# A reordered opening and a last group taken by pairs of tiles, in a gated long-convolution attention with a routed feed-forward layer

**Profile.** How to read it: one execution, slowest core, us unless ns; L and a number is a source line. 1 busy time by engine, 2 the same in 40 slices (tenths; PEclk the granted TensorE clock), 3 DMA queues, 4 the chain that set the end, 5 groups by cost and what they waited for, 6 DMA issues and landing times.

```text
span 412.9 us, 6491 instructions
## 1 busy us (share of the span) xinstructions
PE 370.7 (90%) x1888; PEld 298.0 (72%) x1888; DVE 209.3 (51%) x654; ACT 128.8 (31%) x390; POOL 275.0 (67%) x304
## 2 busy tenths in 40 slices
PE   0799999899899888899999999999999999999920
PEld 0689999799799665567777777777777767777720
DVE  5598687987997816323333333333333323333364
ACT  2144133233223345233333333333333333333200
POOL 5988798778774200467877778777777778887410
PEclk9999999999999957899999999999999999999985
DMA  7999996001001001159999999999999995555579
GB/s 268 390 366 330 276 280 196 1 0 65 1 2 66 1 0 64 54 140 296 259 249 241 259 274 255 266 245 264 267 249 223 267 230 93 98 86 70 110 230 332
DMA packets 45361, 75.96 MB, mean 184 GB/s; under 512 B 4912, under 2 KB 27952, under 8 KB 45200
## 3 DMA queue, kind: packets, MB, share of 16 engines
q1 hardware_dynamic: 33040, 56.68, 43.2%
q0 software_dynamic: 12288, 18.88, 24.5%
HBM read 57.81 MB, written 17.73 MB: 183 GB/s over the span
## 4 chain that ended last, share of the span: by engine, by line
PE 74%; DVE 10%; DMA 8%; issue 2%; POOL 2%; ACT 1%; SPq 0%; POOLq 0%; DVEq 0%; ACTq 0%
PE bank L950 25%; PE bank L973 18%; PE bank L873 6%; DMA routed_sum<-prod,slot_token 5%; PE bank L960 4%; PE bank L858 4%; PE bank L859 4%; PE bank L860 4%; PE bank L983 3%; DVE rank_hot L535 2%; DVE prod L432 2%; PE bank L907 2%; DMA kv<-routed_sum 2%; DVE st L411 1%; PE bank L931 1%
## 5 line engine op out<-in xcount | busy, mean ns | idle before, releaser
L388 POOL DMA_INDIRECT routed_sum<-prod,slot_token x64 | 101.4, 1585 | 36.6 <-issue 15.5
L378 POOL DMA_INDIRECT qT<-token_rows,slot_token x64 | 67.9, 1060 | 38.5 <-DVE slot_token L666 19.3
L950 PE MATMUL bank<-w_sb,xn 128*128 128x352 f32 x256 | 86.5, 460 | 1.3 <-DVE he L561 0.8
L561 DVE TENSOR_TENSOR he<-ge,bank 128x176 f32<-128x176 f32 x93 | 31.4, 337 | 102.6 <-ACT ge L759 102.6
L759 ACT ACTIVATE ge<-bank 128x176 f32<-128x176 f32 x93 | 29.5, 317 | 148.0 <-PE bank L950 148.0
L328 POOL TENSOR_TENSOR kv<-kT 128x256 f32<-128x256 f32 (+1 forms) x128 | 64.7, 534 | 10.9 <-PE bank L860 10.7
L973 PE MATMUL bank<-wb_sb,xn 96*128 96x256 f32 x256 | 65.9, 379 | 0.0
L950 PEld LDWEIGHTS bank<-w_sb,xn 128*128 128x128 f32 x256 | 48.3, 190 | 18.9 <-issue 2.0
L432 DVE TENSOR_TENSOR prod<-bank,qT 128x128 f32<-128x128 f32 (+1 forms) x192 | 50.6, 323 | 13.5 <-PE bank L860 13.4
L572 DVE TENSOR_SCALAR prod<-bank,qT 128x256 f32<-128x256 f32 x64 | 31.0, 484 | 35.2 <-PE bank L973 31.5
L973 PEld LDWEIGHTS bank<-wb_sb,xn 96*128 96x128 f32 x256 | 43.5, 190 | 3.5
(11 more groups left out here) (102 smaller groups left out, 449.6 us busy)
## 6 DMA issues: line engine op xcount, KB each, us to landing
w_sb<-in_wa SPq DMA_DIRECT2D x64, 352.0 KB, 5.1
wb_sb<-in_wb SPq DMA_DIRECT2D x64, 192.0 KB, 5.2
routed_sum<-blank SPq DMA_DIRECT2D x2, 2176.0 KB, 20.7
token_rows<-rows SPq DMA_DIRECT2D x16, 160.0 KB, 1.9
T<-in_taps SPq DMA_DIRECT2D x4, 512.0 KB, 7.2
T<-routed_sum SPq DMA_DIRECT2D x4, 512.0 KB, 4.9
X<-in_x SPq DMA_DIRECT2D x1, 1536.0 KB, 12.4
kT<-in_ctx SPq DMA_DIRECT2D x1, 1536.0 KB, 15.5
```

Of the source, the lines that this page charges most:

```text
L378: pool.indirect_dma_start(out=xe[:, s, :], out_offset=None, in_=xf_dram, in_offset=bass.IndirectOffsetOnAxis(ap=slot_token[:, e:e + 1], ax ...
L388: pool.indirect_dma_start(out=acc_dram[i], out_offset=bass.IndirectOffsetOnAxis(ap=slot_token[:, e:e + 1], axis=0), in_=ye[:, e % YE_R, :] ...
L950: last = pe.matmul(HH[i % 2][:, 0:2 * FI], lhsT=xeT[:, e % 2, k, :] if routed else xfT(e // 2, k), rhs=w_sb[:, e % WR, k * 2 * FI:(k + 1) ...
```

**Old kernel.**

- median of 3 runs: 416.21 us (414.82 to 416.88)
- profiled execution, its own time: 415.03 us
- its span in the profile: 412.9 us
- mean granted TensorE clock: 0.962
- TensorE matmul busy: 370.7 us, 90%
- TensorE weight load busy: 298.0 us, 72%
- VectorE busy: 209.3 us, 51%
- ScalarE busy: 128.8 us, 31%
- GpSimd busy: 275.0 us, 67%

**Reference program.**

```python
x = x + xattn(ctx, ctx, layernorm(x), ssm_kernel, D, 8)
#   kv = einsum('bhil,bhjl->bijhl', k, v); y = causal_conv(kv, ssm_kernel)
#   out = einsum('bijhl,bhil->bjhl', y + kv * D, q)
x = x + ffn(layernorm(x), ...)
#   scores = softmax(xf @ gate_w.T); gate_vals, idx = top_k(scores, 6)
#   buf[expert, pos] = token, pos = running count of the expert's choices
#   h = silu(xe @ w1[e]) * (xe @ w3[e]); ye = h @ w2[e]
#   out = sum over the 6 of gate * ye  +  (silu(xf @ sw1) * (xf @ sw3)) @ sw2
```

**Patch.** Opening: rank_no is made ahead of the first norm's scale on GpSimd, the other constants behind heads 17 and 20. The 16 diagonals D * anti are made by ScalarE, 8 ahead of the first norm and 8 behind it, and no longer by one VectorE instruction. TensorE convolves head 0 ahead of the first transposes of q, and VectorE adds the fourth quarter of the diagonals after head 3. The norm, transposes and copies of q of groups 1 to 3 move to later heads.

Last group: VectorE adds the halves of the last chunk (three heads, then one); sum, copy, transposes, residual, norm, logits and maximum go by pairs of tiles. On TensorE, ScalarE and VectorE the router's steps stand ahead of several projections of the shared expert. The logits of the last group lie in the banks of the transposes.

```diff
+STATS_AT = (3, 4, 8, 9, 17, 18)
+SCALE_AT = (9, 14, 23)
+NORM_AT = (12, 21)
+Q_AT = (11, 15, 23)
...
+        OL = (bank[3][:, 0:P], bank[6][:, 0:P])
...
+        def logit(g, j):
+            if g < GROUPS - 1:
+                return bank[6][:, j * E:(j + 1) * E]
+            return TR[j // 2][:, (j % 2) * E:(j % 2 + 1) * E]
...
             def scale1(g):
...
+                if g == 0:
+                    return
                 pool.wait_ge(ln1_rstd, g + 1)
...
+            numbers(rank_no, 1, 0)
             scale1(0)
...
-                if n == 0:
+                if n == H + 1:
                     more_constants()
+                if n == H + 4:
+                    numbers(expert_no, -1, E)
...
-                if n in (8, 9, 10):
-                    scale1(n - 7)
+                if n in SCALE_AT:
+                    scale1(SCALE_AT.index(n) + 1)
...
             hidden(0)
-            scale2(GROUPS - 1)
+            scale2(GROUPS - 1, B - GB, B - 2)
+            scale2(GROUPS, B - 2, B)
             hidden(1)
...
+            def fold_last(heads, used):
+                dve.wait_ge(y_used, used)
+                half = HD // 2
+                src = prod[:, (CHUNKS - 1) % 2, half:HD, :, heads, :].rearrange("p i a h j -> p i a (h j)")
+                dst = prod[:, (CHUNKS - 1) % 2, 0:half, :, heads, :].rearrange("p i a h j -> p i a (h j)")
+                dve.tensor_tensor(dst, dst, src, ALU.add).then_inc(last_half, 1)
...
-            dve.tensor_tensor(dtap, anti[:, :].unsqueeze(1).to_broadcast([P, H, P]),
-                              dsk[:, :].unsqueeze(2).to_broadcast([P, H, P]), ALU.mult).then_inc(s_dmul, 1)
...
+            dve.wait_ge(ln1_rstd, 1)
+            dve.tensor_tensor(nmr1[:, 0:GB], nm1[:, 0:GB], rs1[:, 0:GB], ALU.mult).then_inc(ln1_scale, 1)
+            add_diagonal(0)
+            add_diagonal(1)
+            add_diagonal(2)
             for n in range(NH):
+                if n == 3:
+                    add_diagonal(3)
+                    dve.wait_ge(s_tready, H // 4)
...
+                if n == NH - 2:
+                    fold_last(slice(0, CH - 1), NH - 1)
+                if n == NH - 1:
+                    fold_last(slice(CH - 1, CH), NH)
                 between(n)
             g, t = GROUPS - 1, B - GB
             decode(g - 1)
             onehots(t - 4)
             gated_first(0)
-            onehots(t - 3)
             for j in range(GB):
                 x2(t + j)
                 stats2(t + j)
-            moments2(g)
+                if j % 2:
+                    moments2(t + j - 1, t + j + 1)
             gated_first(1)
+            onehots(t - 3)
             onehots(t - 2)
+            largest(g, (0,))
             finish(0)
+            largest(g, (1,))
             onehots(t - 1)
+            best(g)
+            choose(g)
             gated_first(2)
             finish(1)
-            largest(g)
-            best(g)
-            choose(g)
-            hidden(3)
-            finish(2)
             keys_of(g)
...
+            hidden(3)
+            finish(2)
+            hidden(4)
+            finish(3)
...
+            def diagonal(h):
+                act.activation(dtap[:, h, :], anti[:, :], ACT.Identity, scale=dsk[:, h:h + 1]).then_inc(s_dmul, 1)
+
+            act.wait_ge(s_d, 16)
+            act.wait_ge(s_setup, 1)
+            for h in range(H // 2):
+                diagonal(h)
             norm1(0)
+            for h in range(H // 2, H):
+                diagonal(h)
             evac_q(0)
...
             tanh_first(0)
+            evac_last(0)
+            evac_last(1)
             hot(t - 4)
-            evac_o(CHUNKS - 1)
+            tanh_first(1)
             evac_hidden(0)
+            norm2(g, (0, 1))
+            evac_xf(g, 0)
+            norm2(g, (2, 3))
             hot(t - 3)
-            tanh_first(1)
-            norm2(g)
+            evac_xf(g, 1)
+            softmax(g, (0, 1))
+            hot(t - 2)
+            softmax(g, (2, 3))
             evac_hidden(1)
...
-            transpose_q(0)
             for n in range(NH):
                 g, d = divmod(n, H)
                 conv(n)
-                if n in (7, 11, 14):
-                    transpose_q((n - 4) // 3)
+                if n == 0:
+                    transpose_q(0)
+                if n in Q_AT:
+                    transpose_q(Q_AT.index(n) + 1)
...
             up(0)
-            sum_over_i(CHUNKS - 1)
+            last_sum(0)
+            last_sum(1)
+            pe.wait_ge(o_ready, CHUNKS)
+            pe.wait_ge(xfT_ready, 2 * g)
+            transpose_o_pair(g, 0)
+            pe.wait_ge(o_ready, CHUNKS + 1)
+            transpose_o_pair(g, 1)
+            up(1)
+            hidden_in(0)
+            up(2)
+            down(0)
             table(t - 4)
-            hidden_in(0)
-            transpose_o(g)
-            up(1)
-            down(0)
+            transpose_xf(g, 0)
+            logits(g, 0)
+            transpose_xf(g, 1)
             table(t - 3)
-            up(2)
+            logits(g, 1)
             hidden_in(1)
-            transpose_xf(g, 0)
-            transpose_xf(g, 1)
             table(t - 2)
             down(1)
+            up(3)
+            ranks(g)
+            hidden_in(2)
             table(t - 1)
-            logits(g)
-            hidden_in(2)
             down(2)
-            up(3)
             up(4)
-            ranks(g)
-            hidden_in(3)
-            down(3)
             table(t)
             table(t + 1)
             table(t + 2)
             table(t + 3)
+            hidden_in(3)
+            down(3)
             up(5)
```

More of the change, by code:

```diff
@@ L300, in _, with numbers @@
                                base=0, pattern=[[-1, P]], channel_multiplier=1).then_inc(s_setup, 1)
+            def numbers(to, step, first):
+                pool.iota(to[:, :, :], pattern=[[step, to.shape[1]], [0, TOPK]], base=first, channel_multiplier=0,
+                          allow_small_or_imprecise_dtypes=True).then_inc(s_setup, 1)
             def more_constants():
@@ L446, in stats2, with moments2 @@
                 dve.bn_stats(st2[:, t, :], X[:, t, :]).then_inc(ln2_stat, 1)
-            def moments2(g):
-                for t in range(GB * g, GB * g + GB):
+            def moments2(a, b):
+                for t in range(a, b):
                     dve.wait_ge(ln2_stat, t + 1)
                     dve.bn_aggr(mv2[:, t, :], st2[:, t, :]).then_inc(ln2_aggr, 1)
-                tiles = slice(GB * g, GB * g + GB)
-                dve.wait_ge(ln2_aggr, GB * g + GB)
+                tiles = slice(a, b)
+                dve.wait_ge(ln2_aggr, b)
@@ L469, in best, with largest @@
-            def best(g):
-                dve.wait_ge(ex_ready, GB * g + GB)
+            def largest(g, pairs=(0, 1)):
+                for pair in pairs:
+                    dve.wait_ge(logit_done, 2 * g + pair + 1 if g == GROUPS - 1 else 2 * g + 2)
+                    if g:
+                        dve.wait_ge(negm_ready, 2 * g - 1)
+                    for j in (2 * pair, 2 * pair + 1):
+                        last = dve.max(top[:, j, :], logit(g, j))
+                    last.then_inc(top_done, 1)
+                for pair in pairs:
+                    dve.wait_ge(top_done, 2 * g + pair + 1)
+                    if g:
+                        dve.wait_ge(ex_ready, GB * g)
+                    dve.tensor_scalar(negm[:, 2 * pair:2 * pair + 2], top[:, 2 * pair:2 * pair + 2, 0], -1.0, None,
+                                      ALU.mult).then_inc(negm_ready, 1)
@@ L471, in best @@
+            def best(g):
+                for j in range(GB):
+                    dve.wait_ge(ex_ready, GB * g + j + 1)
+                    if g and j == 0:
+                        dve.wait_ge(replaced, g)
+                    last = dve.max(top8[:, j, :], ex[:, j, :])
+                last.then_inc(best_done, 1)
                 if g:
                     dve.wait_ge(score_ready, GB * g)
-                    dve.wait_ge(replaced, g)
                 dve.reciprocal(rsum[:, :], exsum[:, :]).then_inc(rsum_ready, 1)
-                for j in range(GB):
-                    last = dve.max(top8[:, j, :], ex[:, j, :])
@@ L702, in evac_q, with evac_last @@
                                    TR[lb][:, :], ACT.Copy).then_inc(q_ready, 1)
+            def evac_last(pair):
+                act.wait_ge(osum_done, CHUNKS + pair)
+                w = CH * HD
+                tiles = o[:, :, :].rearrange("p (l t) c -> p l t c", l=LB)
+                act.activation(tiles[:, :, 2 * pair:2 * pair + 2, P - w:P],
+                               OL[pair].rearrange("p (l t w) -> p l t w", l=LB, t=2), ACT.Copy).then_inc(o_ready, 1)
             def evac_o(c):
@@ L710, in evac_o, with norm2 @@
                                ).then_inc(o_ready, 1)
-            def norm2(g):
-                act.wait_ge(ln2_scale, g + 1)
-                for j in range(GB):
+            def norm2(g, tiles=range(GB)):
```

(55 more changed lines are left out.)

98 lines of the change are left out of this document (38 added, 60 removed).

**After the run.** Run time went down by 2.5%.

| | before | changed |
|---|---|---|
| median | 416.28 us (414.82 to 416.88, 4 runs) | 405.38 us (403.70 to 407.52, 4 runs) |
| ratio, 95% interval | | 0.9746 [0.9693, 0.9799] |
| span of the profiled execution | 412.9 us | 403.7 us |
| up projection behind head 63 starts (timeline) | 132.96 us | 128.72 us |
| slot_token starts | 168.24 us | 154.74 us |

The kernel is faster by about 11 us. The transition is here the time from the up projection behind head 63 to the first transposes of gathered rows. In the two profiled executions 4.2 us come from the heads, 5.2 us from the transition (40.9 to 35.6 us), and the expert stage keeps its length. The executions of one kernel differ by some microseconds; medians are of all runs, ratios leave disturbed runs out.

The account below looks back on a forecast made before the run. TensorE was taken to bound the kernel's middle, but to wait for serial chains in the opening and transition; 416.2 - 5.5 (opening) - 8.5 (transition) = 402.2 us, range 397 to 409 us.

Parts of the forecast that it names:

- serial chains: Opening and transition: TensorE waits there for a serial chain, so time taken from the chain should be gained in full.
- The opening, 5.5 us forecast: Start of the kernel: 4.5 us of GpSimd's gap before head 1 plus 1 us of statistics should be gained.
- the constants that GpSimd made between heads 0 and 1: Opening: moving them should let head 1's convolution start at about 13 us instead of 16.95; gap counted as 4.5 us.
- 1 us to the statistics: Opening: VectorE's statistics set the pace after its first product; four of six pairs move behind head 7, gaining 1 us.
- Its smaller steps: Opening: VectorE's first product at about 14 us against 14.6; head 1's convolution at about 13 us.
- The transition, 8.5 us forecast: Last group to gathered rows: five savings total 8.5 us; first rows' transposes at about 160 us against 174.00.
- The last sum: Transition: it takes 3.45 us; folded on VectorE first it should take half, 1.7 us less.
- One-hots moved behind the residual: Transition: moving the one-hots behind the residual should gain 1 us.
- The router's steps first: Transition: one of two up projections (3.58 us together) goes behind the rank matmuls; router put first gains 2.1 us.
- Norm and logits by pairs: Last group: norm's activations (2.08 us) and logits (3.44 us) overlap by pairs, gaining 1.5 and 2.2 us.
- The clock itself: Transition: much ran at granted clock 0.50; a shorter norm wait may keep it up, only half of that counted on.
- The strongest way to the other side: ScalarE's diagonals and longer queue keep TensorE at half clock; gains lost, about 3 us more, 419 us; slower 0.04.

**Why the prediction was right, and where its terms were not.**

The forecast was 402.2 us, 397 to 409, with a chance of 0.92 that it is faster; the kernel took 405.38 us against 416.28, ratio 0.9746 [0.9693, 0.9799]. That both stretches waited for serial chains, and that the expert stage behind them passes the gain on in full, held: between the first transposes of gathered rows and the end lie 239.1 us before and 239.3 us after. Both gains were over-rated, and the causes inside them were partly others.

**The main cause.** The gain has two parts that add. With the opening's part alone the kernel took 412.34 us (ratio 0.9912), with the last group's part alone 410.97 us (0.9830). In the opening it comes from the statistics of groups 1 to 3, which moved from behind heads 0 to 5 to behind heads 3, 4, 8, 9, 17 and 18: with them alone put back the kernel took 410.99 us, ratio 0.9867. In the last group it comes from taking norm and logits by pairs of tiles, which shortens TensorE's waits and so keeps its clock up: with both in one piece again the kernel took 413.37 us, ratio 0.9900, and with useless matmuls put into TensorE's waits the same kernel took 406.14 us.

**The opening, 5.5 us forecast, 4.2 us measured** (up projection behind head 63 at 128.72 us against 132.96). The forecast gave 4.5 us to the constants that GpSimd made between heads 0 and 1, and 1 us to the statistics. This step failed, and that its total came near is in part luck: with all constants put back between heads 0 and 1 the up projection stood at 128.65 us, no later, and with the statistics alone put back behind heads 0 to 5 it stood at 133.62 us. The gap in front of head 1 was real, but it was not the last wait: VectorE, too, stood behind head 0's product, for the rest of x, whose DMA landed at 16.6 us, and then had six pairs of statistics to do within six heads, while TensorE waited for its products. The forecast had read the statistics on the chain, but gave them 1 us and did not look up the DMA ahead of them. The gain also shrank on the way: of the lead of 6.4 us at head 10, 1.5 us were gone at head 24, where the moved constants cost 0.6 us and the moved statistics 0.7 us (with either put back this stretch took that much less). The forecast had no term for this. Its smaller steps held: VectorE's first product at 14.12 us (about 14 forecast), head 1's convolution at 12.69 us (about 13).

**The transition, 8.5 us forecast, 5.2 us measured** (40.9 to 35.6 us); the first gathered rows were to be transposed at about 160 us and were at 164.36. The forecast added up what the chain to slot_token loses and took it for the gain at the rows. The lead over the kernel before was 6.0 us at the residual's first sum (4.2 of them the opening's), 8.8 us at the first transposes of the normed rows, 12.7 us at the end of the logits and 13.5 us at slot_token, but only 9.5 us at the gathered rows: behind slot_token TensorE has its own work to do. By term:
- The last sum, 1.7 us: it went from 3.45 to 2.05 us, 1.4 us, and TensorE waits 0.3 us for VectorE's second addition ahead of it.
- One-hots moved behind the residual, 1 us: nothing, as VectorE had waited 1.66 us for TensorE's transposes there in the kernel before. The residual's first sum started 6.0 us sooner (133.00 against 138.99 us), of which the opening has 4.2 and the last sum with its wait 1.1; the other 0.7 us come from a table step on TensorE that no longer stands between the sum and these transposes.
- The router's steps first, 2.1 us: between the end of the logits and slot_token 0.8 us were gained, and at the rows nothing could be seen of what was tested. With item 3's transposes and down projection put back ahead of the last table steps, slot_token came 2.9 us later, but the first rows' transposes did not (163.45 us), and the kernel took 404.98 us. Behind the table TensorE has the shared expert's projections to do in any case, 9.4 us in the changed kernel from slot_token to the rows, and the gathered rows are not what it waits for. The up projection moved behind the rank matmuls was not put back by itself. Next to the constants this was the largest miss of the sum.
- Norm and logits by pairs, 3.7 us: the split is what the gain hangs on, but much of the mechanism is the clock. Taken in one piece again they cost some 6 us (ratio 0.9900); with matmuls in TensorE's waits the same kernel took 406.14 us and its clock never fell in the transition. The logits themselves went from 3.44 to 2.14 us because the clock was full: 16 such matmuls in one piece took 1.96 us in an earlier group. The pairs shorten the waits, and with the waits stretches at half clock go: 17.0 us of the transition before, 10.2 us after, by the mean granted clocks of its windows.
- The clock itself: the forecast said that it would count on half of what the clock may give, but gave it no term of its own in its sum. In the kernel before, useless matmuls in TensorE's waits took the transition from 40.9 to 36.2 us with nothing reordered. By 0.29 us for a microsecond at half, as transitions of one code with 3.4 to 13.6 us at half show, 6.8 us less at half are worth 2.0 of the 5.2 us; this is an estimate, and the other 3.2 us are then the shorter chain and the halved sum. TensorE's busy time says nearly the same: the matmuls other than the last sum's took 2.3 us less. The experiments do not split the two more sharply, as some filling may stand on the chain and the changed kernel was not filled.

The Trainium skill, "TensorE: Matmul & The Clock Gate", section "Part 1: The HAM clock gate", says that "the default state is throttled, and activity releases the throttle". The kernels with useless matmuls agree: with added work and no other change, granted clock 1.00 in windows that had shown 0.58 (norm in one piece) and 0.50 (before).

The strongest way to the other side was that ScalarE's diagonals and its longer queue put TensorE to new waits, which keep it at the half clock. It did not come: with the diagonals back on VectorE the up projection was 0.6 us later, not sooner, which is less than traces of one opening differ by, and the transition had less at the half clock than before, not more.

**What to carry to other kernels.**

A gap on the engine that feeds a pipeline is only worth its length if no other engine stands still at the same time for another reason: look for every wait that ends in the same stretch, DMA landings first, before a gap is counted as gain. Work with no deadline (here the statistics of later groups) is dear behind the first heads of a pipeline, where the engine that does it sets the pace: there it cost 4 to 5 us, and behind later heads 0.7 us. An item moved off one gap is still done somewhere: the constants cost 0.6 us at their new place. Where TensorE is alternately busy and waiting, ask of every transition how long the clock is at half and what wait preceded it; shortening or filling that wait can pay more than the wait itself (here a wait of 1.75 us for the norm's rows, and some 6 us of the kernel's time). And an earlier result is worth nothing if the engine that needs it still has other work ahead in its queue.

**What the runs showed of the hardware.**

Useless work made a kernel faster: 30 extra matmuls of 128 columns in the kernel before, ratio 0.9889 [0.9853, 0.9925]. The mean granted clock of its transition rose from 0.79 to 1.00, and nothing else was changed.

A microsecond at the half clock cost less than half a microsecond where TensorE also waits for others: five transitions of one code, with 3.4 to 13.6 us at the half clock, took 33.4 to 36.3 us, about 0.29 us more for each microsecond at half. And waits of under 2 us, between stretches of work, stood before the fall: 1.75 us with the norm in one piece.

Several of GpSimd's instructions took much longer while VectorE worked on large float32 tiles. In the kernel before, GpSimd's product of 4 columns took 1.64 us beside VectorE's product of the diagonals (6.72 to 9.01 us), and the same product in group 1 of the changed kernel 0.20 us; the two affine selects took 0.74 and 0.73 us beside VectorE's sums into T:

```profile
7.42 1.64 POOL L320 TENSOR_TENSOR nmr<-nm,rs 128x4 f32<-128x4 f32 x1
...
10.41 0.74 POOL L303 TENSOR_SCALAR_AFFINE_SELECT tri<-tri 128x128 bf16<-128x128 bf16 x1
```

and 0.28 us each in the kernel with the constants put back, where VectorE stood still until 12.33 us:

```profile
11.95 0.28 POOL L320 TENSOR_SCALAR_AFFINE_SELECT tri<-tri 128x128 bf16<-128x128 bf16 x1
```

Not every instruction was slower: the making of rank_no took 2.53 us there and 2.54 us with the constants put back, where VectorE's sums into T ran beside it.

The Trainium skill, "Trainium Architecture — The Big Picture", section "What this means for kernel authors", states that within the engine side of SBUF only the port pair of VectorE and GpSimd contends, as an exclusive lock; the rows of the product and of the selects agree with it, but no run here isolates the port.
